# A fused attention and feed-forward kernel: the scale folded into the first normalisation, the gate product issued in eighths, new orders

**Trace summary.** One profiled execution on the slowest core, in us unless ns is written; L12 is line 12 of the kernel. 1 busy time (PEld: TensorE's weight loads), 2 busy tenths in 40 slices (PEclk: granted clock), 3 DMA queues, 4 the chain that ended last, 5 costly groups with the idle time before them and its releaser, 6 DMA issues.

```text
span 171.0 us, 2357 instructions
## 1 busy us (share of the span) xinstructions
PE 161.2 (94%) x801; PEld 118.3 (69%) x801; DVE 120.0 (70%) x309; ACT 89.9 (53%) x140; POOL 16.4 (10%) x33
## 2 busy tenths in 40 slices
PE   5976699999999999999999999999999999999992
PEld 1323244578888888876888764876888888888881
DVE  0698799999999999977887698963286245505203
ACT  3188797856990588516157274415955708700000
POOL 3030212000020300022200030004004000000000
PEclk9999999999999999999999999999999999999999
DMA  3999999949999699364895609652993996200303
GB/s 81 390 385 421 370 383 357 249 84 362 403 394 283 150 242 305 70 108 78 153 276 111 77 11 201 115 103 53 199 122 46 202 238 254 94 29 2 123 0 123
DMA packets 22187, 32.69 MB, mean 191 GB/s; under 512 B 13856, under 2 KB 13856, under 8 KB 22176
## 3 DMA queue, kind: packets, MB, share of 16 engines
q1 hardware_dynamic: 20016, 25.20, 46.1%
q0 software_dynamic: 2016, 7.34, 23.2%
q10 hardware_dynamic: 144, 0.00, 0.0%
HBM read 22.05 MB, written 4.19 MB: 154 GB/s over the span
## 4 chain that ended last, share of the span: by engine, by line
PE 83%; DMA 8%; DVE 3%; SPq 2%; issue 1%; ACT 1%
PE ps_odd L1031 26%; PE ps_even L1031 26%; PE ps_att L977 10%; PE ps_g L1013 6%; DMA ring<-in_ctx 5%; DMA x_sb<-in_x 3%; PE ps_g L1016 2%; PE ps_even L977 2%; PE ps_t L958 2%; PE ps_even L1074 1%; PE ps_odd L1074 1%; PE ps_odd L1072 1%; PE ps_even L1073 1%; PE ps_odd L1073 1%; PE ps_even L1072 1%
## 5 line engine op out<-in xcount | busy, mean ns | idle before, releaser
L1031 PE MATMUL ps_even<-w_hi,yt 128*128 128x512 f32 x128 | 36.6, 395 | 0.0
L1031 PE MATMUL ps_odd<-w_hi,yt 128*128 128x512 f32 x128 | 36.4, 402 | 0.0
L1031 PEld LDWEIGHTS ps_odd<-w_hi,yt 128*128 128x128 f32 x128 | 23.6, 188 | 5.2
L1031 PEld LDWEIGHTS ps_even<-w_hi,yt 128*128 128x128 f32 x128 | 23.7, 188 | 5.1
L977 PE MATMUL ps_att<-c,c1t 128*128 128x512 f16 x96 | 23.0, 379 | 0.2 <-ACT c1t L420 0.2
L1031 PE MATMUL ps_even<-w_lo,yt 128*128 128x512 f32 x64 | 20.1, 392 | 0.0
L1031 PE MATMUL ps_odd<-w_lo,yt 128*128 128x512 f32 x64 | 18.8, 391 | 0.0
L1013 PE MATMUL ps_g<-ag,yt 128*128 128x272 f32 x64 | 16.5, 332 | 0.0
L977 PEld LDWEIGHTS ps_att<-c,c1t 128*128 128x128 f16 x96 | 8.8, 98 | 10.9 <-issue 1.8
L630 DVE BATCH_NORM_STATS2 stats<-x_sb 128x6 f32<-128x512 f32 x16 | 11.0, 686 | 5.1 <-DMA x_sb<-in_x 4.9
L408 ACT ACTIVATE qc<-ring,q_in,q_rec 128x1024 uint16<-128x1024 f32 x11 | 13.4, 1232 | 1.8 <-issue 1.0
(11 more groups left out here) (108 smaller groups left out, 251.4 us busy)
## 6 DMA issues: line engine op xcount, KB each, us to landing
ring<-in_ctx SPq DMA_DIRECT2D x12, 512.0 KB, 9.4
w_raw<-in_w_t SPq DMA_DIRECT2D x8, 512.0 KB, 7.0
x_sb<-in_base_b POOLq DMA_DIRECT2D x8, 512.0 KB, 6.4
out_x<-x_sb SPq DMA_DIRECT2D x16, 256.0 KB, 2.6
x_sb<-in_x SPq DMA_DIRECT2D x7, 512.0 KB, 5.3
x_sb<-zfix POOLq DMA_DIRECT2D x6, 512.0 KB, 5.9
x_sb<-in_ctx SPq DMA_DIRECT2D x4, 512.0 KB, 5.6
ag_raw<-in_ag_t SPq DMA_DIRECT2D x1, 544.0 KB, 7.6
```

The lines of the kernel that those rows point to most:

```text
L1031: pe.matmul(ffn_bank[t % 2][h][:, :], rows_of(part, t, k), w[:, k, h * HALF:(h + 1) * HALF], start=start, stop=False)
```

**Old kernel.**

| what | value |
|---|---|
| time, median of 3 (lowest to highest) | 172.59 us (172.28 to 173.08) |
| span of the profiled execution | 171.0 us |
| TensorE (PE) busy | 161.2 us, 94% |
| VectorE (DVE) busy | 120.0 us, 70% |
| ScalarE (ACT) busy | 89.9 us, 53% |
| GpSimd (POOL) busy | 16.4 us, 10% |
| read from HBM, written | 22.05 MB, 4.19 MB |

**Computes.**

```python
def fake_quant(x, scale, zp):
    q = jnp.clip(jnp.round(x / scale + zp), 0.0, 255.0)
    return (q - zp) * scale
x = x + fake_quant(layernorm(x), s1, z1) @ fake_quant(ctx, s2, z2)     # ctx: (2, 1024, 1024)
y = layernorm(x)
weights, selected = top_k(y @ gate_w.T, 2)                             # 8 experts
w_full = sum(one_hot(selected, 8) * softmax(weights)[..., None])
low = einsum('bsd,erd->ebsr', y, lora_A)                               # rank 16
x = x + y @ base_w.T + base_b + 2 * einsum('ebsr,eor,bse->bso', low, lora_B, w_full)
```

**Change tried.** x1_scale becomes part of the variance (q_sq holds s*s, EPS*s*s and -0.5*s*s): ScalarE's first guess for the first normalisation is then 1 / (s * std), and the Newton step on VectorE gives the quantisation's factor qa itself. The products of the scales go from VectorE to GpSimd. low_and_gate takes the slice k as an argument, so that its eighths can be called one by one. The call lists of SyncE, GpSimd, ScalarE, VectorE and TensorE are reordered. The diff, cut to its core:

```diff
             for k in range(0, 4):
                 load_context(k)
-            for k in range(2, 4):
-                load_x(k)
-                load_context(k + 2)
-            for k in range(6, 9):
+            load_x(2)
+            load_context(4)
+            load_x(3)
+            for k in range(5, 8):
                 load_context(k)
-            load_w(0)
-            load_context(9)
-            load_w(1)
             load_ag()
-            load_w(2)
-            load_w(3)
-            load_context(10)
-            load_x(4)
-            for k in range(4, 8):
+            for k in range(0, 4):
                 load_w(k)
             load_b()
+            for k in range(4, 7):
+                load_w(k)
+            load_context(8)
+            load_x(4)
+            load_context(9)
+            load_context(10)
+            load_w(7)
...
+            def square_constants():
+
+                pool.wait_ge(q_loaded, 16)
+                chain(pool.tensor_scalar(q_sq[:, 0:1], q_in[:, 0:1], q_in[:, 0:1], 1.0, ALU.mult, ALU.mult))
+                pool.tensor_scalar(q_sq[:, 1:2], q_sq[:, 0:1], EPS, 1.0, ALU.mult, ALU.mult).then_inc(pool_step, 1)
+                steps[0] += 1
+                chain(pool.tensor_scalar(q_sq[:, 2:3], q_sq[:, 0:1], -0.5, 1.0, ALU.mult, ALU.mult))
+                pool.tensor_scalar(ss, q_in[:, 0:1], q_in[:, 2:3], 1.0, ALU.mult, ALU.mult).then_inc(sq_ready, 1)
+
+            def quant_constants():
+                pool.wait_ge(q_ready, 1)
+                pool.wait_ge(sq_ready, 1)
+                chain(pool.tensor_scalar(ssd1, ss, q_d[:, 1:2], 1.0, ALU.mult, ALU.mult))
+                chain(pool.tensor_scalar(ssd2, ss, q_d[:, 3:4], 1.0, ALU.mult, ALU.mult))
+                pool.tensor_scalar(ssdd, ssd1, q_d[:, 3:4], float(S2), ALU.mult, ALU.mult).then_inc(ss_ready, 1)
...
+            square_constants()
             scale_context(2)
             scale_context(5)
+            quant_constants()
...
-                act.activation(ln_v[:, ln, t:t + 1], mv[:, ln, t, 1:2], ACT.Ln,
-                               bias=eps[:, :]).then_inc(logv_ready[ln], 1)
+                if ln == 0:
+
+                    if t == 0:
+                        act.wait_ge(sq_ready, 1)
+                    act.activation(ln_v[:, ln, t:t + 1], mv[:, ln, t, 1:2], ACT.Ln,
+                                   bias=q_sq[:, 1:2], scale=q_sq[:, 0:1]).then_inc(logv_ready[ln], 1)
+                else:
+                    act.activation(ln_v[:, ln, t:t + 1], mv[:, ln, t, 1:2], ACT.Ln,
+                                   bias=eps[:, :]).then_inc(logv_ready[ln], 1)
                 act.wait_ge(logv_ready[ln], t + 1)
...
             first_guess(0, 0)
             scale_context(0)
             scale_context(1)
+            take_c1t(0)
             first_guess(0, 1)
-            take_c1t(0)
             scale_context(3)
             scale_x(1)
+            scale_context(4)
             first_guess(0, 2)
-            scale_context(4)
             take_c1t(1)
+            first_guess(0, 3)
             scale_context(6)
             scale_context(7)
-            first_guess(0, 3)
             scale_x(2)
             zero_point_columns(0)
             scale_x(3)
             take_c1t(2)
+            split_w_hi(0)
...
-            def quant_constants():
-                dve.wait_ge(q_ready, 1)
-                chain(dve.tensor_scalar(ss, q_in[:, 0:1], q_in[:, 2:3], None, ALU.mult))
-                chain(dve.tensor_scalar(ssd1, ss, q_d[:, 1:2], None, ALU.mult))
-                chain(dve.tensor_scalar(ssd2, ss, q_d[:, 3:4], None, ALU.mult))
-                dve.tensor_scalar(ssdd, ssd1, q_d[:, 3:4], float(S2), ALU.mult, ALU.mult).then_inc(ss_ready, 1)
...
             def x_constants(t):
 
-                sharpen(0, t)
-                if t == 0:
-                    dve.wait_ge(q_ready, 1)
-                if t == 0:
-                    chain(dve.tensor_scalar(qa[:, t:t + 1], rstd[:, 0, t:t + 1], q_rec[:, 0:1], None, ALU.mult))
-                    dve.tensor_scalar(qb[:, t:t + 1], mv[:, 0, t, 0:1], qa[:, t:t + 1], q_in[:, 1:2],
-                                      ALU.mult, ALU.subtract).then_inc(qb_ready, 1)
-                    return
-                chain(dve.tensor_scalar(qn[:, t:t + 1], rstd[:, 0, t:t + 1], q_rec[:, 0:1], -1.0, ALU.mult, ALU.mult))
-                dve.tensor_scalar(qa[:, t:t + 1], rstd[:, 0, t:t + 1], q_rec[:, 0:1], None,
-                                  ALU.mult).then_inc(dve_step, 1)
-                steps[0] += 1
-                dve.tensor_scalar(qb[:, t:t + 1], mv[:, 0, t, 0:1], qn[:, t:t + 1], q_in[:, 1:2],
-                                  ALU.mult, ALU.add).then_inc(qb_ready, 1)
+                g = r0[:, 0, t:t + 1]
+                dve.wait_ge(r0_ready[0], t + 1)
+                chain(dve.tensor_scalar(r_v[:, 0, t:t + 1], mv[:, 0, t, 1:2], EPS, g, ALU.add, ALU.mult))
+                chain(dve.tensor_scalar(r_h[:, 0, t:t + 1], r_v[:, 0, t:t + 1], g, q_sq[:, 2:3], ALU.mult, ALU.mult))
+                chain(dve.tensor_scalar(qa[:, t:t + 1], r_h[:, 0, t:t + 1], 1.5, g, ALU.add, ALU.mult))
+                dve.scalar_tensor_tensor(out=qb[:, t:t + 1], in0=mv[:, 0, t, 0:1], scalar=qa[:, t:t + 1],
+                                         in1=q_in[:, 1:2], op0=ALU.mult, op1=ALU.subtract,
+                                         reverse1=True).then_inc(qb_ready, 1)
...
             first_tile()
+            cut_context(0)
             variance(0, 1)
-            cut_context(0)
             cut_context(1)
+            cut_context(2)
             x_constants(1)
-            cut_context(2)
+            cut_context(3)
             variance(0, 2)
-            cut_context(3)
             cut_x(1)
-            x_constants(2)
             cut_context(4)
             variance(0, 3)
+            x_constants(2)
             cut_context(5)
+            x_constants(3)
             cut_context(6)
-            quant_constants()
             cut_context(7)
-            x_constants(3)
+            cut_x(2)
             add_attention(0)
-            cut_x(2)
             add_zfix(0)
             cut_x(3)
...
-            def low_and_gate(t):
-                if t == 0:
-                    pe.wait_ge(ag_ready, 1)
-                    pe.wait_ge(ylo_ready, 2)
-                elif t == 1:
-                    pe.wait_ge(top_ready, 1)
+            def low_and_gate(t, k):
+                if k == 0:
+                    if t == 0:
+                        pe.wait_ge(ag_ready, 1)
+                        pe.wait_ge(ylo_ready, 2)
+                    elif t == 1:
+                        pe.wait_ge(top_ready, 1)
+                    else:
+                        pe.wait_ge(ltlo_ready, t)
+                if k % 4 == 0:
+                    pe.wait_ge(ylo_ready, 2 * t + k // 4 + 1)
+                h, l = rows_of(0, t, k), rows_of(1, t, k)
+
+                if k == KT - 1:
+                    pe.matmul(ps_g[:, 0:AG], l, ag[:, k, 0, :], start=False, stop=False)
+                ins = pe.matmul(ps_g[:, 0:2 * AG], h, ag[:, k, :, :].rearrange("p a n -> p (a n)"),
+                                start=(k == 0), stop=(k == KT - 1))
+                if k < KT - 1:
+                    pe.matmul(ps_g[:, 0:AG], l, ag[:, k, 0, :], start=False, stop=False)
                 else:
-                    pe.wait_ge(ltlo_ready, t)
-                for k in range(KT):
-                    if t >= 1 and k % 4 == 0:
-                        pe.wait_ge(ylo_ready, 2 * t + k // 4 + 1)
-                    h, l = rows_of(0, t, k), rows_of(1, t, k)
-
-                    if k == KT - 1:
-                        pe.matmul(ps_g[:, 0:AG], l, ag[:, k, 0, :], start=False, stop=False)
-                    ins = pe.matmul(ps_g[:, 0:2 * AG], h, ag[:, k, :, :].rearrange("p a n -> p (a n)"),
-                                    start=(k == 0), stop=(k == KT - 1))
-                    if k < KT - 1:
-                        pe.matmul(ps_g[:, 0:AG], l, ag[:, k, 0, :], start=False, stop=False)
-                ins.then_inc(ag_done, 1)
+                    ins.then_inc(ag_done, 1)
...
             keep_warm(0)
+            keep_warm(1)
             transpose_c1(0)
-            keep_warm(1)
+            column_sums_first(0)
             keep_warm(2)
-            column_sums_first(0)
-            column_sums_first(1)
             for k in range(0, 3):
                 attention(0, k)
+            column_sums_first(1)
             column_sums_first(2)
+            attention(0, 3)
             column_sums_first(3)
             transpose_c1(1)
+            attention(0, 4)
             column_sums_first(4)
-            attention(0, 3)
-            attention(0, 4)
-            column_sums_first(5)
-            column_sums_first(6)
-            for k in range(5, 8):
-                attention(0, k)
-            column_sums_first(7)
             for k in range(0, 4):
                 attention(1, k)
+            column_sums_first(5)
+            attention(1, 4)
```

(255 more changed lines are left out.)

170 lines of the change are left out of this document (80 added, 90 removed).

**Forecast.** The prediction took TensorE to set the end. Head and gate gains gave 172.6 - 0.9 - 1.3 = 170.4 us; it predicted 170.5 us, range 169.2 to 172.2, faster 0.74, within 0.5% 0.15, slower 0.11.

**Outcome.** Faster: a run takes 0.67% less time than it did.

The changed kernel took 171.59 us (median; 171.25 to 171.89) against 172.69 us of the kernel before, timed beside it: 1.10 us less, a ratio of 0.9933 with a 95% interval of 0.9913 to 0.9954. In a second series the same kernel stood at 0.9908 (0.9871 to 0.9945). The gain is thus 1.1 to 1.4 us by the medians, and 0.5 to 1.3 per cent by the two intervals. Ratios leave out the few executions that took over 1.5% longer than the fastest of their kernel; medians do not.

The account below looks back on a forecast made before the run.

Parts of the forecast that it names:

- TensorE sets the end: From 40 to 60 us TensorE never idles; only filling the head's holes or shortening its own work cuts the time.
- The head, 0.9 us: TensorE has tiles 0 and 1 and both transposes behind it near 27.1 us instead of about 28.0 us: 0.9 us gained.
- The gate, 1.3 us: About 21 of 64 gate pairs get a wide fp16 product behind them, each saving 0.063 us of weight load: 1.3 us.
- The way to the other side: Later loads of context blocks 8 to 15, or later gate results, leave TensorE waiting: about 173.8 us; slower 0.11.
- The sum: Head and gate gains taken from the time before: 172.6 - 0.9 - 1.3 = 170.4 us; the tail stays.

Follow-up runs that it names:

- again: The changed kernel with no edit, timed once more beside the kernel before: 171.29 us beside 172.67 us, ratio 0.9908.

**Why the prediction was right in its direction and too large in its size.**

The time fell by 1.10 us to 171.59 us, inside the range of 169.2 to 172.2 us; the forecast was 170.5 us, a fall about twice as large. The range was wide: any gain from 0.5 to 3.5 us lay in it. The main cause has two parts. In the head, the first 30 us or so, TensorE gets through the same attention products about 1 us sooner, counted from the scaling of context block 6 on ScalarE (11.65 us instead of 12.69 us). Behind it, gate products issued among fp16 attention products instead of in one piece save 0.66 us. With the gates of tiles 2 to 5 in one piece again and all else as changed, the kernel stood at 0.9959 of the kernel before; with the whole head as before and the gate in eighths, at 0.9972. Their product is 0.9931, and the whole change measured 0.9933 and, in a second series, 0.9908; each of these ratios is uncertain by 0.002 to 0.004.

**TensorE sets the end: right.** It was full from 40 to 60 us before and is full there after (20.00 of 20 us), and every wait of it that the profile after lists lies in the first 27 us. So what the head and the gate save arrives at the end.

**The head, 0.9 us: right in size, and by the means named, as far as the traces show it.** With the new head and whole gates the kernel was 0.41% or 0.7 us under before. The prediction named three means: tile 1's products ahead of the column sums, tile 2 cut ahead of the added attention, and fewer steps on VectorE. None that was tried alone in the kernel before gave a gain: the fold alone (the scale in the variance, the products of the scales on GpSimd) stood at 0.9995 of the kernel before, TensorE's new list alone at 1.0004, both together at 1.0019. With TensorE's list alone the trace shows why: it ran through tile 1's products and then waited 1.49 us, because VectorE cut tile 2 only at 24.20 us, behind the attention's addition, though ScalarE had scaled it by 22.38 us.

Taking one of the three out of the changed kernel shows the same from the other side. The load of context block 6 comes at a different moment in each execution, so the table counts from the moment at which ScalarE takes up that block to TensorE's first transpose of y, the normalised rows of the linear layer; the same products stand ahead of it in every row. Each row is one trace, the first row three.

| kernel | block 6 scaled from | first transpose of y | between |
|---|---|---|---|
| changed; again; with whole gates | 18.72; 18.80; 18.93 us | 30.37; 30.45; 30.58 us | 11.65 us each |
| TensorE's list of the head as before | 18.38 us | 30.80 us | 12.42 us |
| lists of ScalarE and VectorE up to tile 3 as before | 19.60 us | 32.05 us | 12.45 us |
| constants as before, on VectorE | 18.93 us | 31.57 us | 12.64 us |
| whole head as before | 18.46 us | 31.15 us | 12.69 us |

The whole head is worth 1.0 us by this count, and each part left out loses 0.8 to 1.0 us of it: by these traces the three pay only together. With the old constants, for example, the cut of block 7 came 3.5 us after ScalarE took up block 6, in the changed kernel 2.4 us after it. The times of these kernels are too uncertain to show it (0.9966, 0.9930, 0.9972 and 0.9972, each by 0.003 to 0.004), and the 0.9930 with the old lists of ScalarE and VectorE leans the other way. That point stays open, though fold and TensorE's list without those lists gave no gain in the kernel before (1.0019).

**The gate, 1.3 us: the step that failed, by half.** It took 0.063 us for each pair of gate products beside fp16 products, as if a pair would then cost its columns alone, 0.173 us. It counted 21 such pairs, and the trace after has 21 narrow products with an fp16 product behind them; the price was wrong. Taking the eighths out of the changed kernel cost 0.66 us from the first transpose of y to the end, 0.03 us a pair. The ends of the products in the traces show where the rest went. The 272-column product takes 0.173 us behind a narrow one and 0.126 us behind an fp16 product of 512 columns, where its columns at the rate of an fp16 series would take 0.115 us (an estimate: 272 / 512 of 0.216 us). 17 more of them stand behind an fp16 product than with whole gates, which saves 0.8 us. An fp16 product of 512 columns takes 0.216 us behind another and 0.232 us behind the narrow gate product, with 18 more of them behind a gate product, which gives 0.3 us back. The narrow product of a tile's last slice stands behind a wide one in four tiles more and takes 0.065 us instead of 0.11, which saves 0.2 us.

As I read it, the narrow product is too short to cover the weight load of an fp32 product behind it (189 ns in the profile after) and long enough for an fp16 one (98 ns): an fp16 product takes as long behind it as behind an fp32 product of 512 columns (0.230 to 0.232 us). So the weight load was covered, as the prediction said. What it put at nothing was that fp32 products cost more than their columns, and that an fp16 product of 512 columns takes 0.016 us longer behind an fp32 product of 136, 272 or 512 columns. Why these two prices are there no run shows. The Trainium skill, "TensorE: Matmul & The Clock Gate", section "Back-to-back issue gap", says that in a stream of weight loads and matmuls the spacing of the matmuls is set by both together. This trace agrees: the same 272 columns take 0.173 or 0.126 us by what stands ahead of them.

The trace before held a sign of the first price that the prediction passed over: twelve wide fp32 products took 2.75 us, 0.229 us each, and eight fp16 ones of the same 512 columns 1.74 us, 0.2175 us each.

**The way to the other side: did not come.** It was that later loads of the context's second half, or gate results that end later, leave TensorE waiting in stretches where it never waited. No such wait is among those of the profile after. With the old head and the new gate one of 0.24 us did show up, ahead of tile 5's attention, in one trace; with it the new gate gained only 0.2 us there on the kernel before. The new order of the loads and the other orders behind the head saved nothing there either: from the first transpose of y to the end the kernel with whole gates needs 136.17 us, the kernel before 136.07 us for the same products.

**The sum** was 2.2 us of gain; 0.7 to 1.0 us and 0.5 to 0.7 us were there, the first by the times and by the traces, the second by the ratio with the old head and by the stretch behind the head. The difference between the two spans, 171.0 and 169.1 us, looks like a better hit than it was: 0.46 us of it is the first load, which came later in the one execution that was profiled before.

**What to carry to other kernels.**

Before counting on a column-only price, look in the rows at what a product of the same kind takes behind a wide one, and at what the product behind it then takes: here the narrow product of 136 columns left 0.047 us of its fp32 neighbour uncovered, and of that 0.016 us was paid again at the next fp16 product. When one engine's holes are filled with work from later in its list, ask what that work had been covering: with TensorE's list alone reordered, the hole only moved to the next tile. Undoing each half of a change by itself shows where a gain comes from; where loads land at a different moment in each execution, count from the landing or from the first work on it, which here brought three traces to the same 11.65 us.

**What the runs showed of the hardware that was not expected.**

The fp16 products pay for an fp32 neighbour: the first product of 512 columns took 0.232 us behind the 136-column fp32 product, 0.230 to 0.232 us behind an fp32 product of 512 columns, and 0.216 us behind another fp16 product or an fp32 transpose of 128 columns. And the head depends on when loads land from one execution to the next: ScalarE began to scale context block 6 at 18.72 us, and in executions of two other versions at 18.31 and 19.60 us, with the loads ahead of it in the same order; in the last two it had waited 0.75 and 0.74 us for the load. This spread is as large as the head's gain, so moments of the head can be compared between executions only from a common event on.
